# A two-layer conditioned transformer on eight cores: value sums turned by VectorE, q/k rows turned by DMAs, biases moved to ScalarE, and new orders of work

## What was changed

- Value sums: VectorE's transpose of 32x32 blocks (step swap) reads them from PSUM in place of ScalarE's copy and TensorE's turn; the division writes one tile, and a second VectorE transpose turns it back in place of TensorE's turn and ScalarE's copy. The rows of the projection weight are loaded in an order that fits this.
- q/k rows of jobs 1, 2 and 3 are turned by DMA transposes issued by SyncE, straight from SBUF to SBUF; keep.0 to keep.3 and turn.0 to turn.3 remain for job 0 alone.
- First feed-forward biases: in layer 1 as the bias operand of ScalarE's GELU (four instructions of 256 columns in place of two of 512); in layer 0 VectorE adds that of the value half, and the gate half keeps its matmul.
- The qkv bias pass goes last in its group; the Newton step of the norms has one link less.
- The projection of job 3 runs by halves of its inner dimension into other banks; the last feed-forward parts use other banks.
- The input x of sequence 0 is loaded earlier, and all four lists of steps are new. In ScalarE's, the squares of sequence 1 (a01.sq) no longer stand ahead of a00.h.

```diff
--- before.py
+++ after.py
+DMA_JOBS = (1, 2, 3)
...
     "ACT": """
-        c00.tanh.0 c00.t1tanh.0 a00.sq.0 a00.sq.1 w00.qkv.0 w00.qkv.1 a01.sq.0 a00.h.1 a00.h.0 a01.sq.1
-        a00.hi.0 a00.v.0 a00.hi.1 w00.fc.0 a00.keep.0 a00.keep.2 a00.keep.4 b00.exp.0 b00.exp.1 a00.keep.5
...
+        c00.tanh.0 a00.sq.0 a00.sq.1 c00.t1tanh.0 w00.qkv.0 w00.qkv.1 a00.h.1 a00.h.0 a00.hi.0 a00.v.0
+        a00.hi.1 a01.sq.0 a01.sq.1 a00.keep.0 a00.keep.2 a00.keep.4 b00.exp.0 b00.exp.1 a00.keep.5 b00.exp.2
...
+        a01.qkv.2 b00.st.15 b00.values.2 b00.values.3 a01.qkv.3 a01.score.0 a01.score.1 a01.score.2
+        a01.score.3 b00.proj.0 b00.proj.1 a01.score.4 a01.score.5 a01.turn.4 c00.warm.1 a01.score.6
...
-        oT = sb("oT", [P, 2, 2, TOK])
-
-        den, on, o32 = sb("den", [P, TT, HEADS, 1]), oT[:, 0], oT[:, 1]
+        swapped, den = sb("swapped", [P, 2 * TOK]), sb("den", [P, 2, 2 * QUADS, 1])
+        on, oT = sb("on", [P, TOK]), sb("oT", [P, 2, TOK])
...
+        def fc_out(stream, layer, n):
+
+            return (pF + [pT, pF[0]])[n] if stream == "f" and layer else fc_bank[stream][n % 2]
+
+        def proj_out(job, t):
+
+            return (pS if job == 2 * SEQS - 1 else proj_bank)[t][:, 0:D]
...
+        def turned_base(job):
+            return 8 * by_pe(job) + 4 * by_dma(job)
...
+            def turn_by_dma(job):
+                s = job % SEQS
+                for t in range(TT):
+                    sp.wait_ge(sem("a_rows"), 4 * job + 2 * (t + 1))
+                    if t == 0:
+                        after(sp, "b_done", TT * (job - 1))
+                    for half in range(2):
+                        pairs = slice(PAIRS // 2 * half, PAIRS // 2 * (half + 1))
+                        heads = slice(HEADS // 2 * half, HEADS // 2 * (half + 1))
+                        for dst, src, signal in ((kT, k_rows, f"a_kT{half}"), (qT, q_rows, f"a_qT{half}{t}")):
+                            sp.dma_start_transpose(dst[s][:, pairs, t * P:(t + 1) * P],
+                                                   src[:, t, heads].rearrange("p h c -> p (h c)")).then_inc(sem(signal), 16)
...
             load(w_t1, a["t1"].rearrange("(k p) n -> p k n", p=P), "t1_in")
+            load_x(0)
             for n in range(2):
                 for k in range(KT):
                     load(w_t2[k][:, n], a["t2"][k * P:(k + 1) * P, n * 2 * D:(n + 1) * 2 * D], f"t2_{n}{k}_in")
                 if n == 0:
-                    load_x(0)
...
+            turn_by_dma(1)
...
+            turn_by_dma(2)
+            turn_by_dma(3)
...
-                elif kind == "evict":
-                    act.wait_ge(sem("b_values"), 4 * job + 2 * n + 2)
-                    act.activation(oT[:, n].rearrange("p q t -> p (q t)"), pV[:, :], ACT.Copy).then_inc(sem("b_oT"), 1)
-                elif kind == "o":
-                    act.wait_ge(sem("b_on_turned"), TT * job + n + 1)
-                    act.activation(o32[:, :, n * P:(n + 1) * P], tiles(on_bank[n][:, 0:D]), ACT.Copy).then_inc(
-                        sem("b_o"), 1)
...
-                    src = fc_bank[stream][n % 2][:, :]
-                    hi = parts16[stream][0][:, 2 * n:2 * n + 2].rearrange("p a t -> p (a t)")
-                    act.activation(wide[stream][:, n % 2], src, ACT.Gelu_apprx_tanh).then_inc(sem(f"{stream}_gelu"), 1)
-                    act.activation(hi, src, ACT.Gelu_apprx_tanh).then_inc(sem(f"{stream}_gelu"), 1)
+                    for j in range(2):
+                        src = fc_out(stream, layer, n)[:, j * TOK:(j + 1) * TOK]
+                        b = b_col[:, FC1_B + 2 * n + j:FC1_B + 2 * n + j + 1]
+                        act.activation(wide[stream][:, n % 2, j * TOK:(j + 1) * TOK], src, ACT.Gelu_apprx_tanh, bias=b).then_inc(
+                            sem(f"{stream}_gelu"), 1)
...
-                own.link(dve.tensor_tensor(r[:, 3], r[:, 2], r[:, 2], ALU.mult))
-                own.link(dve.scalar_tensor_tensor(out=r[:, 3], in0=r[:, 3], scalar=-0.5, in1=r[:, 1], op0=ALU.mult,
-                                                  op1=ALU.mult))
-                own.link(dve.scalar_tensor_tensor(out=r[:, 4], in0=r[:, 3], scalar=1.5, in1=r[:, 2], op0=ALU.add,
+                for t in range(TT):
+                    y = r[:, 2, t:t + 1]
+                    own.add(dve.tensor_scalar(r[:, 3, t:t + 1], r[:, 1, t:t + 1], y, y, ALU.mult, ALU.mult))
+                own.settle()
+                own.link(dve.scalar_tensor_tensor(out=r[:, 4], in0=r[:, 3], scalar=-3.0, in1=r[:, 2], op0=ALU.add,
...
+                elif kind == "swap":
+                    dve.wait_ge(sem("b_values"), 4 * job + 2 * n + 2)
+                    dve.transpose(swapped[:], pV[:, :]).then_inc(sem("b_swapped"), 1)
                 elif kind == "on":
-                    dve.wait_ge(sem("b_heads"), job + 1)
-                    o = pX[n][:, :].rearrange("p (h c) -> p h c", c=2 * HD)
+                    if n == 0:
+                        after(dve, "b_proj", TT * job)
+                    dve.wait_ge(sem("b_swapped"), 2 * job + n + 1)
+                    o = swapped[:].rearrange("p (b c) -> p b c", c=QUAD)
                     own.link(dve.reciprocal(den[:, n], o[:, :, HD:HD + 1]))
-                    dve.tensor_tensor(by_heads(on[:, n]), o[:, :, 0:HD], den[:, n].to_broadcast([P, HEADS, HD]),
-                                      ALU.mult).then_inc(sem("b_on"), 1)
+                    dst = on[:].rearrange("p (b q c) -> p q b c", q=2, c=HD)
+                    o = o.rearrange("p (q b) c -> p q b c", q=2)
+                    scale = den[:, n].rearrange("p (q b) e -> p q b e", q=2).to_broadcast([P, 2, QUADS, HD])
+                    own.link(dve.tensor_tensor(dst, o[:, :, :, 0:HD], scale, ALU.mult))
+                    dve.transpose(oT[:, n], on[:]).then_inc(sem("b_o"), 1)
...
-                    dve.tensor_tensor(hid["f"][:, n], pF[n % 2][:, 0:TOK], work["f"][:, n % 2, 0:TOK], ALU.mult).then_inc(
-                        sem("f_hid"), 1)
+                    dve.scalar_tensor_tensor(out=hid["f"][:, n], in0=pF[n % 2][:, 0:TOK], scalar=b_col[:, FC0_B + n:FC0_B + n + 1],
+                                             in1=work["f"][:, n % 2, 0:TOK], op0=ALU.add, op1=ALU.mult).then_inc(
+                                                 sem("f_hid"), 1)
...
+                    if job in DMA_JOBS:
+                        if n == 1:
+                            pe.wait_ge(sem("a_v"), job + 1)
+                        if n % 8 == 0:
+                            pe.wait_ge(sem(f"a_kT{n // 8}"), 16 * TT * (by_dma(job) + 1))
+                        if n % 8 in (0, 2):
+                            pe.wait_ge(sem(f"a_qT{n // 8}{n % 8 // 2}"), 16 * (by_dma(job) + 1))
...
-                elif kind == "heads":
-
-                    pe.wait_ge(sem("b_exp"), HEADS * (job + 1))
-                    pe.wait_ge(sem("b_oT"), 2 * (job + 1))
-                    for t in range(TT):
-                        for g in range(2):
-                            for q in range(2):
-                                col = (2 * g + q) * P
-                                ins = pe.transpose(pX[t][:, col:col + P], oT[:, g, q, t * P:(t + 1) * P], id32[:])
-                    ins.then_inc(sem("b_heads"), 1)
-                elif kind == "on_turn":
-
-                    pe.wait_ge(sem("b_on"), TT * job + n + 1)
-                    for k in range(KT):
-                        ins = pe.transpose(on_bank[n][:, k * P:(k + 1) * P], on[:, n, k * P:(k + 1) * P], id32[:])
-                    ins.then_inc(sem("b_on_turned"), 1)
                 elif kind == "proj":
                     if s == 0 and n == 0:
-                        pe.wait_ge(sem(f"ao{layer}_in"), 16)
-                    pe.wait_ge(sem("b_o"), TT * job + n + 1)
-                    ins = accumulate(proj_bank[n][:, 0:D],
-                                     [(o32[:, k, n * P:(n + 1) * P], weights["ao", layer][:, k]) for k in range(KT)])
-                    ins.then_inc(sem("b_proj"), 1)
+                        pe.wait_ge(sem(f"ao{layer}_in"), 16 * 2 * 4)
+                    if job < 2 * SEQS - 1:
+                        pe.wait_ge(sem("b_o"), 2 * (job + 1))
+                        ins = accumulate(proj_bank[n][:, 0:D],
+                                         [(oT[:, k, n * P:(n + 1) * P], weights["ao", layer][:, k]) for k in range(KT)])
+                        ins.then_inc(sem("b_proj"), 1)
+                    else:
+                        pe.wait_ge(sem("b_o"), 2 * job + n + 1)
+                        if n == 0:
+                            pe.wait_ge(sem("a_max"), 16 * 2 * SEQS)
+                            pe.wait_ge(sem("a_keep7"), 2 * SEQS)
+                        for t in range(TT):
+                            ins = pe.matmul(proj_out(job, t), oT[:, n, t * P:(t + 1) * P], weights["ao", layer][:, n],
+                                            start=(n == 0), stop=(n == KT - 1))
+                            if n == KT - 1:
```

(114 more changed lines are left out.)

100 lines of the change are left out of this document (58 added, 42 removed).

## The program it belongs to

```python
# layer 0: 16 heads of 16 channels, RMS norm, rotary positions, SwiGLU
tp = _swiglu(time_emb @ w_t1 + b_t1) @ w_t2 + b_t2
shift1, scale1, shift2, scale2 = jnp.split(tp, 4, axis=-1)
h = _rmsnorm(x, g1) * (1.0 + scale1[:, None, :]) + shift1[:, None, :]
x = x + _mha(h, w_qkv, b_qkv, w_ao, b_ao, n_head)
h = _rmsnorm(x, g2) * (1.0 + scale2[:, None, :]) + shift2[:, None, :]
x = x + _ffn(h, w_fc, b_fc, w_fo, b_fo)      # _swiglu(x @ w_fc + b_fc) @ w_fo + b_fo

# layer 1: layer norm, padding mask, gated residuals, GELU
mod = jax.nn.silu(c) @ ada_w.T + ada_b
shift_msa, scale_msa, gate_msa, shift_mlp, scale_mlp, gate_mlp = jnp.split(mod, 6, axis=1)
h = _modulate(_layernorm(x), shift_msa, scale_msa)
x = x + gate_msa[:, None, :] * _attention(h, padding_mask, qkv_w, qkv_b, proj_w, proj_b)
h = _modulate(_layernorm(x), shift_mlp, scale_mlp)
h = jax.nn.gelu(h @ fc1_w.T + fc1_b, approximate=True) @ fc2_w.T + fc2_b
x = x + gate_mlp[:, None, :] * h

# attention of both layers, per head
attn = softmax(q @ k.T / 4)                  # layer 0: q and k rotated; layer 1: masked
out = attn @ v
```

## The kernel as it stood

| | |
|---|---|
| time, median of 3 runs | 203.39 us (202.65 to 203.89) |
| profiled execution, its own time | 202.69 us |
| span of the profiled core, slowest of 8 (196.9 to 200.5) | 200.5 us |
| PE (TensorE matmul) busy | 179.0 us, 89% |
| DVE (VectorE) busy | 142.3 us, 71% |
| ACT (ScalarE) busy | 111.2 us, 55% |
| POOL (GpSimd) busy | 37.4 us, 19% |
| granted TensorE clock, mean of the profiled core | 0.983 |

### Profiler output for the unedited kernel

One profiled execution on the slowest core, in us unless ns is written; L12 is line 12 of the kernel. 1 busy time (PEld: TensorE's weight loads), 2 busy tenths in 40 slices (PEclk: granted clock), 3 DMA queues, 4 the chain that ended last, 5 costly groups with the idle time before them and its releaser, 6 DMA issues.

```text
span 200.5 us, 4028 instructions; the slowest of 8 cores (196.9 to 200.5 us)
## 1 busy us (share of the span) xinstructions
PE 179.0 (89%) x1548; PEld 116.3 (58%) x1548; DVE 142.3 (71%) x373; ACT 111.2 (55%) x210; POOL 37.4 (19%) x53
## 2 busy tenths in 40 slices
PE   7489878899999899999789999989979988979993
PEld 3134444343565487875649778754745435768882
DVE  4364799997999978574668787775789962576144
ACT  2051292669993846573676235379853887648120
POOL 8184125042555000003030000010000410030000
PEclk9969999969999999999999999999999999999999
DMA  6899994230005760000000000000000000000002
GB/s 134 180 314 275 375 262 154 68 93 2 3 0 163 260 211 3 0 0 0 3 0 0 3 0 0 3 0 3 3 0 0 5 0 3 0 0 0 3 26 78
DMA packets 8658, 13.18 MB, mean 66 GB/s; under 512 B 2356, under 2 KB 5944, under 8 KB 8640
## 3 DMA queue, kind: packets, MB, share of 16 engines
q1 hardware_dynamic: 8216, 12.90, 21.7%
q10 hardware_dynamic: 424, 0.04, 0.2%
HBM read 12.40 MB, written 0.53 MB: 65 GB/s over the span
## 4 chain that ended last, share of the span: by engine, by line
PE 44%; issue 19%; DVE 17%; ACT 7%; DMA 5%; SPq 4%; POOL 1%; POOLq 0%; DVEq 0%; ACTq 0%
DVE neg_max L813 8%; PE pV L1010 6%; DMA x<-in_x 5%; PE pF L1055 4%; PE pX L998 4%; PE pF L1068 4%; SPq L349 4%; PE pF L1059 2%; PE pS L1055 2%; PE pS L945 2%; PE pS L983 2%; PE pX L921 2%; DVE rope_c L780 2%; ACT probs L553 1%; PE pS L970 1%
## 5 line engine op out<-in xcount | busy, mean ns | idle before, releaser
L553 ACT ACTIVATE probs<-pX 128x512 f32<-128x512 f32 x64 | 35.7, 598 | 8.4 <-PE pX L998 8.1
L813 DVE TENSOR_REDUCE neg_max<-pS 128x2 f32<-128x512 f32 x44 | 29.4, 683 | 2.2 <-PE pT L983 1.5
L1055 PE MATMUL pF<-h_f,w_fc 128*128 128x256 f16 x160 | 24.0, 273 | 0.0
L998 PE MATMUL pX<-qT,kT 64*128 64x256 f16 x128 | 18.8, 276 | 2.7 <-ACT probs L553 1.7
L865 PE MATMUL pV<-idle 128*128 128x512 f16 x53 | 17.1, 441 | 1.1 <-DVE idle L582 1.1
L1010 PE MATMUL pV<-probs,v_ones 128*32 128x256 f32 x256 | 17.6, 400 | 0.2 <-ACT probs L553 0.2
L983 PE MATMUL pS<-kT,qT 64*128 64x256 f16 x88 | 15.2, 275 | 1.9 <-DVE neg_max L813 1.5
L1055 PEld LDWEIGHTS pF<-h_f,w_fc 128*128 128x128 f16 x160 | 15.7, 98 | 1.8
L467 POOL TENSOR_TENSOR xb<-x,gate 128x512 f32<-128x512 f32 x4 | 5.0, 1268 | 60.3 <-DVE x L723 60.3
L1068 PE MATMUL pF<-w_fo,hidden 128*128 128x256 f32 x64 | 15.5, 387 | 0.0
L1059 PE MATMUL pF<-h_f,w_fc 128*128 128x256 f16 x80 | 15.3, 273 | 0.0
(11 more groups left out here) (197 smaller groups left out, 384.6 us busy)
## 6 DMA issues: line engine op xcount, KB each, us to landing
stage_fc<-in_fc SPq DMA_DIRECT2D x6, 512.0 KB, 14.9
stage_qkv<-in_qkv SPq DMA_DIRECT2D x4, 384.0 KB, 7.2
hidden<-in_ada SPq DMA_DIRECT2D x1, 1536.0 KB, 14.5
w_fo<-in_fo SPq DMA_DIRECT2D x1, 1024.0 KB, 14.7
stage_fc<-in_fo SPq DMA_DIRECT2D x2, 512.0 KB, 7.5
gate<-gates_dram SPq DMA_DIRECT2D x2, 512.0 KB, 4.6
probs<-in_t SPq DMA_DIRECT2D x1, 512.0 KB, 3.8
rope_c<-in_t SPq DMA_DIRECT2D x2, 256.0 KB, 7.5
```

The lines of the kernel that those rows point to most:

```text
L553: act.activation(probs[:, n % PRING].rearrange("p k t -> p (k t)"), pX[n % 2][:, :], ACT.Exp, scale=SCALE).then_inc(sem("b_exp"), 1)
L813: dve.tensor_reduce(neg_max[:, t, 2 * p + e:2 * p + e + 3:2], tiles(use_bank(("score", n))[:, :]), AX.X, ALU.max, negate=True).then_inc(se ...
L998: ins = pe.matmul(pX[n % 2][:, k * TOK:(k + 1) * TOK], kT[s][rows, n // 2, k * P:(k + 1) * P], qT[s][rows, n // 2], start=True, stop=True)
L1055: pe.matmul(dst, w[:, e, k, rows], x16[:, 0, k], start=False, stop=False)
```

## Measured

Slower: a run takes 7.1% more time than it did.

The change made the kernel slower: 217.51 us (median of 4, 216.88 to 218.93) against 203.27 us for the kernel before (median of 4), a ratio of 1.071 with a 95% interval of 1.065 to 1.077. The forecast was 195.4 us, so it missed by 22 us and in direction.

What follows compares the result with a forecast made beforehand. TensorE was taken to bound most of the kernel. From 203.4 us, 9 us for passes removed and 2 us at the start came off and 3 us for DMA transposes was added: 195.4 us, range 187 to 203.

Steps and rivals of the forecast that it cites:

- the hiding of the transposes: q/k rows of three jobs: DMA transposes charged 3 us over three jobs, the rest hidden behind feed-forward work.
- the worth of the work taken off TensorE: Bias passes, value-sum turns and q/k turns: 15.2 us by the chain's prices, 9 us of it counted as gain.
- strongest way to slower: First scores of three jobs: transposes take 12 us a job, TensorE idles some 5 us each, about 207 us; slower 0.14.
- the 11 us of gains: Whole kernel: 9 us from passes taken off TensorE and 2 us from the start.
- two copies saved: VectorE, each job: keep.1 and keep.3 go, paying for most of two swaps of about 0.7 us and two shorter transposes.
- The biases: Bias passes on TensorE: 32 passes at 0.11 us come off, 3.5 us by the chain.
- The start: Ahead of the first h_a: the chain's wait for sequence 1's x load until 19.34 us goes, 2 us gained.

## Afterwards

### Why the prediction was wrong

**The main cause.** Three of the four jobs turn their q and k rows by DMA transposes from one queue, and each of the 24 holds the queue for about 1.27 us before the next may leave. The first scores of a job needed the fifth of eight, so they began 5.8, 7.1 and 5.8 us after the rows were complete, against 3.1, 3.1 and 2.5 us before the change, when TensorE turned them. With the transposes undone and all else kept, the kernel took 1.0205 times the time of the kernel before in place of 1.071: 10 of the 14 us. With the transposes kept and only their order in the queue changed, so that the first score needs the third, it took 1.0163 times.

**How the miss of 22 us divides.** The transposes were charged 3 us and cost 10: 7 us of the miss. All the rest of the change was to gain 11 us, and without the transposes the kernel was still 4 us slower than before: 15 us of the miss. So two steps failed, the hiding of the transposes and the worth of the work taken off TensorE, and the second is the larger part of the miss, though the first is the larger part of the slowdown.

**The transposes, to be hidden behind feed-forward work.** The prediction took 4.6 us or twice that for the eight transposes of a job, from a load of 512 KB that lands in 4.6 us. By the queue they take 8 x 1.27 = 10 us, so their length was nearly right. What failed is the overlap: all but 3 us over three jobs was to be hidden. TensorE takes its steps in a fixed order with the first score next, and it sat idle 4.1, 3.5 and 2.8 us ahead of the three first scores, 11.9 us with the later waits for transposes. The prediction named this as its strongest way to slower (12 us a job, TensorE idle some 5 us each time, 207 us) and gave it 0.14. The mechanism came, but the 207 us still counted the 11 us of gains and priced the idling at its length alone; with less idling than that (11.9 us for 15) the kernel took 217.5 us.

The Trainium skill, VectorE: DVE Perf Modes, "The three transpose paths", lists one 128x128 bf16 transpose at 390 ns on TensorE, 311 ns on VectorE (in 32x32 blocks) and 1309 ns by DMA. That the DMA path takes longest is borne out here, where a DMA transpose of 128x512 fp16 took 2.5 us to land. TensorE's turns of 128x128 fp16 have a mean of 0.22 us each and, issued in a row, eight of them add only 0.45 us to the chain; there the measurement decides.

**The clock, left out of the sum.** Behind each wait TensorE ran at 1.2 GHz: granted clock 0.50 from 64 to 68 us, where two projections of four passes took 2.1 and 1.9 us. In the kernel before they took 1.1 and 1.0 us. With idle matmuls put into the three waits the clock stayed at 1.00 and the kernel took 1.0488 times in place of 1.071, 4.5 us less, though the waits remained. The prediction priced idling at its own length only. The Trainium skill, TensorE: Matmul & The Clock Gate, Part 1, describes this as a gate that is throttled unless activity releases it; the trace agrees, 1.00 while busy and 0.50 after 4.1 us of idling.

**The passes taken off TensorE: counted right, worth nothing.** 15 us of passes went, by the chain's prices, and 9 us of gain were expected. With the transposes undone the kernel was still 2% slower than before. The turning of the value sums by VectorE was run alone on the kernel before, in its old orders: 1.0229. It takes 6 us from TensorE and gives 9 us to VectorE (eight transposes of 128x512 at 0.71 us, eight of 128x256 at 0.45 us), and it hands the release of the value bank from ScalarE, which copied it early, to VectorE, which did its rotary products first. TensorE then waited 1.9 to 2.4 us for the bank in the first sequence's sums, on every core, and on two of the eight, the slowest among them, it went to half clock behind that wait. Most of the loss lies there: from the first row maximum of job 0 to that of job 1 the kernel takes 28.6 us for 26.9 (medians of the eight cores), 30.3 and 31.6 us on the two at half clock, and from job 2 to job 3, where TensorE has fewer passes too, it takes 35.0 for 34.9. The prediction took a TensorE that is busy 10 of 10 us in one stretch for the bound of the whole, and weighed VectorE's added work only against two copies saved. Whether a swap placed earlier in VectorE's list would have kept some of the gain was not run.

**The biases.** At the end of the kernel 16 bias passes fewer should give 1.8 us. From the last residual of the last attention job to the end it takes 23.2 us with the transposes undone and took 23.4 us before. The chain of waits of the kernel with the transposes undone goes through ScalarE there (hidden is the GELU):

```profile
180.77 0.14 ACT hidden L610
180.91 0.23 issue
181.15 0.47 ACT hidden L612
...
183.44 0.36 ACT hidden L612
183.81 0.47 ACT h_a L559
```

The GELU, now in pieces of 256 columns, stands ahead of the activations (h_a) that the last feed-forward part needs; the new list also puts a third GELU step ahead of them, where the old one had two. The chain shows the wait; neither the biases nor the list was run alone, so their shares are open.

**The start.** 2 us were expected, since ScalarE no longer waits there for the second sequence's x. The wait did go, and on the profiled cores h_a starts at 17.51 us in place of 19.78. But only on the slowest core, from which the chain was read, did it hold h_a so long: on the other seven h_a started at 16.6 to 19.1 us before, and on the eight at 15.3 to 17.5 us after. And the first row maximum came no earlier: 29.1 to 32.6 us on the eight cores, 29.0 to 31.8 before. Stretches of the changed kernel and its chain, early:

```profile
14.00:16.00 2.00, 1.44 (x19) 0.74 (x17) 0.72 (x2) 0.00 (x0) 0.54 (x1) 0.50 0.98 340
...
18.00:20.00 2.00, 2.00 (x6) 0.76 (x5) 1.74 (x5) 0.64 (x2) 0.00 (x0) 0.50 1.00 314
```

```profile
16.93 4.27 PE pV L914 x10
21.20 0.57 PE pF L906 x16
21.77 0.97 PE pS L991 x4
```

TensorE runs ten idle matmuls, 4.27 us and mostly at half clock, then a conditioning product, and only then the first qkv product, at 21.7 us; in the kernel before it started at 21.3 on the core with the late x. One wait was removed, and the next steps in TensorE's fixed order took its place.

**What stays open.** Of the 10 us that go with the transposes, the later first scores are 3.9 us (5.8, 7.1 and 5.8 us behind the rows, against 4.3, 4.9 and 5.6 with the transposes undone in the new orders) and the half clock about 4.5; some 1.5 us are not accounted for. In the old orders the transposes cost 21 us; TensorE waited 15.3 us for them there and 11.9 in the new orders, which doesn't account for all of it. The newly ordered lists, the biases, the halved projection and the x load were not run one by one; together with the swaps they stay within 1% of the swaps alone, in either order. The orders only shift the loss: the new lists lose 2.7 us between jobs 2 and 3 (37.6 for 34.9 us), the old ones lose 2.5 us behind the first row maximum of job 3 (56.3 for 53.8 us).
